# One scaling of the FFN input over all columns, two small copies moved to POOL, and ScalarE's pT copy ahead of its v copies

## The chip, the cores and the metric

The kernel runs on one core of a Trainium2 chip. The metric is the device time of one execution in microseconds; each kernel is run several times and the median is given. The engines are TensorE (PE in the profile, with its weight loads as PEld), VectorE (DVE), ScalarE (ACT), GpSimd (POOL) and SyncE (SP), which here only issues DMAs. Each runs its own list of instructions in order, and they wait for each other on semaphores.

## What is computed

Two transformer-like layers on x of 2048 tokens by 128 channels. In each, an attention and an FFN read the same layer-normed input and both are added to x.

```
x  = L0_attn_x                                  # 1 x 2048 x 128
xn = layernorm(x)
x  = x + attn0(xn) + ffn0(xn)
xn = layernorm(x)
x  = x + attn1(xn) + expert_ffn(xn)

attn0: 16 heads of 64 over 4 key/value heads, rmsnorm on q and k, ALiBi bias,
       each token sees itself and the 64 tokens before it
ffn0:  xf = layernorm(xn)*gamma_ln + beta_ln;  g = max|xf| over everything
       xq = clip(xf*128/g, -(128-1e-5), 128-1e-5);  w_q = ternary(weight), beta = mean|weight|
       y  = (xq @ w_q) * (g*beta/128)
attn1: 16 heads of 8, full softmax over the 2048 tokens
expert_ffn: one of 8 experts (here picked once), 128 -> 512 -> 128
```

The number g is a maximum over all 2048 tokens, so no tile of xq can be scaled before the whole layer norm of ffn0 is done.

## The kernel before

The 2048 tokens are 16 tiles of 128. After a prologue (layer norms, transposes, weights) comes a software pipeline over the tiles, written out by hand for each engine as `step(t, u)`, with `u = t % 2` and `v = 1 - u` choosing one of two buffers. `has(t, n)` means that tile t-n exists in this step. Steps 0 to 3 and the last ones are written out, those between are a loop of two steps a turn. A step does tile t's projections and scores, tile t-1's softmax end, transposed probabilities and values, and tile t-2's output projection, its second layer norm and the second layer's q, k and v. Behind the pipeline stands the second layer's attention, 256 us and on, in which VectorE takes row maxima (L860) and ScalarE exponentials (L582); its first pieces are woven into steps 16 and 17 by `early`.

The order of each engine's work inside a step is as follows.

* TensorE: `project(t)` (q at L1144, k at L1148, v at L1149); `project_out(t-2)` (L1208 on the attention values, L1209 on the FFN input `ffx`); the transposed probabilities of tile t-1, first half (L1175); first half of the scores of tile t (L1163), behind `k_copied`; first half of the values of t-1 (L1193), behind both copies of pT; the second halves of the same; between them the transpose of xn1 (L1266) and the second layer's projections (L1275).
* ScalarE: three copies of v (L600, L601 and a shared copy helper whose line is L479); its half of pT (`copy_pT(t-1, 0)`, L479); its half of y; the second half of pT; xn1T (L627); then 16 exponentials (L564) of tile t with three small copies between them. It is signalled `exp_done` after 8 and after 16.
* VectorE: q copy (L889); two copies of the new keys from PSUM (L893, L894); the copy of the old keys (L897), which are the second block of the tile before, from the other buffer; `ffn_input(t-1)` (L808, L811); the reciprocal of the second half of tile t-1 (L848); x1 (L907); its half of pT (L854); statistics; bias (L823) and row maxima (L839) of tile t; xn1 (L931); y (L946); the remainders `rem` (L966); the reciprocal of the first half of tile t (L848).
* POOL: the inverse root for xn1 (L350); `window(t+1)` (L383), a copy of 128 columns made as an addition of zero; normalising the first half of tile t by the reciprocals (L414, two operations); the bf16 parts of the remainders (L423, L426); normalising the second half (L414).

The FFN input of a tile is two operations, the second one waiting for the first:

```
dve.tensor_scalar(ffx[:, u, 0, :], xfT[:, tok(t)], fsc[:, 8:9], LIM, ALU.mult,
                  ALU.min).then_inc(ffx_step, 1)
dve.wait_ge(ffx_step, t + 1)
dve.tensor_scalar(ffx[:, u, 1, :], ffx[:, u, 0, :], -LIM, fsc[:, 9:10], ALU.max,
                  ALU.mult).then_inc(ffx_ready, 1)
```

`fsc` holds the scales as one column per partition; they are known only at the end of VectorE's step 1 (`ffn_scales`), so tile 0's input is made there and the others one a step. `ternary` in step 1 makes the weights of the same product (L751 to L763).

Of the kernel before, what the change touches and what calls it, by code (L numbers as in the profile page):

```python
# [8 lines left out]
ALU = mybir.AluOpType  # L9
# [3 lines left out]
P = 128  # L13
C = 128
# [38 lines left out]
def two_layers(nc, x, wq, wk, wv, wo, q_norm_w, k_norm_w, ffn_w, ln_gamma, ln_beta,  # L53
# [6 lines left out]
    with ExitStack() as ctx:  # L60
        def sb(name, shape, dt=F32):
            return ctx.enter_context(nc.sbuf_tensor(name, shape, dt))

        def sem(name):
            return ctx.enter_context(nc.semaphore(name))
# [52 lines left out]
        ks = sb("ks", [P, 2, 2, 2, P])  # L118
        vs = sb("vs", [P, 2, 2, 2 * C])
        win = sb("win", [C, 2, P])  # L120
        ffx = sb("ffx", [C, 2, 2, P])
        sp = sb("sp", [P, 2, 16, P])
        z0 = sb("z0", [P, 2, 3, 16])
        pTs = sb("pTs", [P, 2, 8, P])
# [57 lines left out]
            sem("p1_ready"), sem("rem_ready"), sem("p2_ready"), sem("split_ready"))  # L182
        scr_w = [sem("scr_w0"), sem("scr_w1")]
        kst_in, kst_tail, scr_tail = sem("kst_in"), sem("kst_tail"), sem("scr_tail")
        ffx_step = sem("ffx_step")
        gate_step, gate_pe, exp_in, exp2_in = sem("gate_step"), sem("gate_pe"), sem("exp_in"), sem("exp2_in")
        q_in = [sem("q_in0"), sem("q_in1")]
        l_scores, l_max, l_slots = sem("l_scores"), sem("l_max"), sem("l_slots")
# [18 lines left out]
        def has(t, lag=0):  # L207

            return not isinstance(t, int) or 0 <= t - lag < T
# [123 lines left out]
        def _(pool):  # L333
# [42 lines left out]
            def window(t, u):  # L376
# [4 lines left out]
                if later(t, 1):  # L381
                    pool.wait_ge(kv_done, t - 1)
                pool.tensor_tensor(win[:, u, :], xnT[:, tok(t)], cst[:, 3:4].broadcast_to([P, P]),  # L383
                                   ALU.add).then_inc(win_ready, 1)

            rstd_a(0)
            rstd_b(0)
            rstd_a(1)
# [11 lines left out]
            def step(t, u):  # L400
                v = 1 - u
                if has(t, 2):

                    pool.wait_ge(mv_ready, (t - 1) * 2)
                    power(rstd3[:, u:u + 1], mv3[:, u, 1:2], 0, 1).then_inc(rstd_ready, 1)
                if has(t, -1) and (not isinstance(t, int) or t + 1 < T):
                    window(t + 1, v)

                def normalize(h):

                    pool.wait_ge(rz_ready, t * 2 + h + 1)
                    for r in (0, 1):
                        hs = slice(8 * h + 4 * r, 8 * h + 4 * r + 4)
                        pool.tensor_tensor(sp[:, u, hs, :], sp[:, u, hs, :],  # L414
                                           z0[:, u, 2, hs].unsqueeze(2).broadcast_to([P, 4, P]),
                                           ALU.mult).then_inc(probs_ready, 1)

                if has(t):
                    normalize(0)
                if has(t, 2):  # L420

                    pool.wait_ge(rem_ready, t - 1)
                    pool.tensor_tensor(parts[:, u, 1], rem[:, u], cst[:, 3:4].unsqueeze(2).broadcast_to([P, 2, P]),  # L423
                                       ALU.add).then_inc(p2_ready, 1)
                    pool.wait_ge(p2_ready, t - 1)
                    pool.tensor_tensor(parts[:, u, 2], rem[:, u], parts[:, u, 1],  # L426
                                       ALU.subtract).then_inc(split_ready, 1)
                if has(t):
                    normalize(1)
# [47 lines left out]
        def _(act):  # L477
# [112 lines left out]
            def step(t, u):  # L590
                v = 1 - u
                early(t, T, 0)
                early(t, T + 1, 5, 6)
                if has(t):
                    act.wait_ge(kv_done, t + 1)
                    if later(t, 1):
# [10 lines left out]
                if isinstance(t, int) and t == 0:  # L607
# [1 line left out]
                    over_rms(2)  # L609
                    over_rms(3)  # L610
                    over_rms_T(2)
                if has(t, 1):
                    copy_pT(t - 1, 0)
                early(t, T, 1)
                if has(t, 1):

# [77 lines left out]
        def _(dve):  # L694
# [106 lines left out]
                dve.tensor_tensor(fsc[:, 9:10], fsc[:, 13:14], fsc[:, 10:11], ALU.mult).then_inc(fsc_ready, 1)  # L801
                dve.wait_ge(fsc_ready, 4)

            def ffn_input(t, u):

                if later(t, 1):
                    dve.wait_ge(x1_done, t - 1)
                dve.tensor_scalar(ffx[:, u, 0, :], xfT[:, tok(t)], fsc[:, 8:9], LIM, ALU.mult,  # L808
                                  ALU.min).then_inc(ffx_step, 1)
                dve.wait_ge(ffx_step, t + 1)  # L810
                dve.tensor_scalar(ffx[:, u, 1, :], ffx[:, u, 0, :], -LIM, fsc[:, 9:10], ALU.max,  # L811
                                  ALU.mult).then_inc(ffx_ready, 1)

            def add_bias(t, u, h):

# [65 lines left out]
            def step(t, u):  # L881
# [3 lines left out]
                if has(t):  # L885
# [5 lines left out]

                    kv = ps[:, 2, 0:2 * P].rearrange("p (j n) -> p j n", j=2)
                    dve.tensor_copy(ks[:, u, :, 1, :], kv)  # L893
                    own = dve.tensor_copy(ks[:, u, :, 0, 0:BLK], kv[:, :, 0:BLK])  # L894
                    if later(t):
                        dve.wait_ge(k_copied, t)
                        dve.tensor_copy(ks[:, u, :, 0, BLK:P], ks[:, v, :, 1, BLK:P]).then_inc(k_copied, 1)  # L897
                    else:
                        own.then_inc(k_copied, 1)
                if has(t, 1) and not (isinstance(t, int) and t == 1):  # L900
                    ffn_input(t - 1, v)
                if has(t, 1):
                    reciprocal(t - 1, v, 1)
                if has(t, 2):
# [50 lines left out]
                    dve.tensor_scalar(dmax[:], ident[:], fsc[:, 5:6], None, ALU.mult).then_inc(amax_ready, 1)  # L955
                if isinstance(t, int) and t == 1:
                    ffn_scales()
                    ffn_input(0, 0)
                early(t, T, 4)
                if has(t, 2):  # L960

# [71 lines left out]
        def _(pe):  # L1033
# [119 lines left out]
            def scores(t, u, h):  # L1153

                pe.wait_ge(q_copied, t + 1)
                pe.wait_ge(k_copied, t + 1)
                if h:
                    pe.wait_ge(v_copied, t + 1)
                for b in range(2):
# [39 lines left out]
            def project_out(t, u):  # L1199
# [6 lines left out]
                    pe.wait_ge(tern_step, 6)  # L1206
                for j in range(CH):
                    pe.matmul(ps[:, 7, 0:C], yTs[:, u, j, :], woT[:, j, :], start=(j == 0), stop=False)  # L1208
                pe.matmul(ps[:, 7, 0:C], ffx[:, u, 1, :], tern[:], start=False, stop=True).then_inc(x1_done, 1)  # L1209

            def score_half(turn, b):
                h, c = turn
# [209 lines left out]
```

## Time and profile before

| what | value |
|---|---|
| median of 3 runs | 870.18 us (869.54 to 870.62) |
| the profiled execution | 871.28 us, span 869.5 us |
| PE busy | 618.4 us (71%) |
| DVE busy | 816.6 us (94%) |
| ACT busy | 790.0 us (91%) |
| POOL busy | 185.5 us (21%) |
| mean granted TensorE clock | 0.644 |

The span is the time from the first to the last instruction; the rest of the execution's time lies around it. Busy shares are means over stages with different limits: the pipeline of the first layer (about 36 to 260 us) and the attention of the second (from there to the end) have to be read apart. A time in a row is a start counted from the beginning of the span. The clock is that of TensorE, 1.00 for 2.4 GHz and 0.50 for 1.2 GHz.

### The profile page before, as it was taken

Reading aid. Unit: us, or ns where it says so; the run is one execution under the profiler, and the core shown is the slowest. Engines: PE = TensorE matmul, PEld = TensorE weight load, DVE = VectorE, ACT = ScalarE, POOL = GpSimd, SP = SyncE. Lnnn points to the kernel's source line nnn. Section 1 sums busy time; section 2 is a strip of 40 time slices with the busy share of each in tenths; the row PEclk is TensorE's granted clock in tenths of the full one; section 3 lists DMA queues with packets and bytes.
Section 4 is the critical chain, followed back from the end, with each engine's and each line's share of the span. In section 5 each row is a group of like instructions: output and inputs, shape, how many; then the busy total and the mean of one; then the engine's idle time right before and its main releaser. Section 6 shows DMA issues by size and latency. Waiting matters only on the chain.

```text
span 869.5 us, 13631 instructions
## 1 busy us (share of the span) xinstructions
PE 618.4 (71%) x3257; PEld 316.3 (36%) x3257; DVE 816.6 (94%) x1163; ACT 790.0 (91%) x1868; POOL 185.5 (21%) x242
## 2 busy tenths in 40 slices
PE   5679999999976666667666576666667666675764
PEld 4668877877853221212112121211212122121211
DVE  6769998998987999999999999999999999999996
ACT  3777877877877999999999999999999999999997
POOL 4425445445431211010101101011010101101010
PEclk9989999999995555555555555555555555555555
DMA  6000022041524100000000000000000000000000
GB/s 176 2 1 13 17 49 43 14 64 27 57 38 86 24 1 21 12 9 21 0 21 0 21 12 9 21 0 21 9 12 12 9 21 0 21 12 9 21 0 6
DMA packets 58996, 19.84 MB, mean 23 GB/s; under 512 B 48988, under 2 KB 58593, under 8 KB 58849
## 3 DMA queue, kind: packets, MB, share of 16 engines
q1 hardware_dynamic: 58976, 19.62, 11.1%
q8 instruction: 8, 0.13, 0.1%
q14 instruction: 12, 0.09, 0.0%
HBM read 13.84 MB, written 5.77 MB: 23 GB/s over the span
## 4 chain that ended last, share of the span: by engine, by line
ACT 44%; issue 30%; PE 12%; DVE 10%; SPq 1%; POOL 1%; DMA 1%; ACTq 1%; DVEq 0%; POOLq 0%
ACT ps L582 29%; ACT sp L564 9%; DVE lnm L860 6%; PE ps L1215 2%; PE ps L1193 2%; PE ps L1175 2%; PE ps L1163 2%; ACT xkT L673 2%; ACT pTs L479 1%; PE ps L1208 1%; DVE yTs L732 1%; PE ps L1144 1%; ACT vs L479 1%; DVE st L704 1%; ACT parts L646 1%
## 5 line engine op out<-in xcount | busy, mean ns | idle before, releaser
L860 DVE TENSOR_REDUCE lnm<-ps 128x1024 f32 (+1 forms) x512 | 586.8, 1212 | 6.0 <-PE ps L1215 5.2
L582 ACT ACTIVATE ps<-ps,lnm 128x1024 f32<-128x1024 f32 x512 | 557.7, 1092 | 5.7 <-DVE lnm L860 1.9
L1215 PE MATMUL ps<-kst,qst 48*128 48x512 bf16 x1024 | 303.2, 602 | 175.2 <-ACT ps L582 170.0
L1215 PEld LDWEIGHTS ps<-kst,qst 48*128 48x128 bf16 x1024 | 52.2, 101 | 406.1 <-ACT ps L582 376.5
L582 ACT ACTIVATION_READ_ACCUMULATOR ps<-ps,lnm (+1 forms) x512 | 102.4, 200 | 0.0
L448 POOL TENSOR_TENSOR fT<-fT,lnm 128x32 f32<-128x32 f32 x16 | 3.9, 246 | 458.3 <-ACT ps L582 458.3
L564 ACT ACTIVATE sp<-sp,z 128x128 f32<-128x128 f32 x256 | 99.0, 394 | 1.7 <-DVE z L839 1.5
L414 POOL TENSOR_TENSOR sp<-sp,z 128x512 f32<-128x512 f32 x64 | 65.3, 1041 | 120.0 <-DVE z L848 120.0
L1317 PE MATMUL ps<-xkT 128*128 128x128 f32 x128 | 39.1, 461 | 15.6 <-ACT ps L582 15.6
L564 ACT ACTIVATION_READ_ACCUMULATOR sp<-sp,z 128x1 f32 x256 | 49.6, 194 | 0.0
L350 POOL TENSOR_TENSOR fT<-fT,cst 128x16 f32<-128x16 f32 x15 | 43.6, 2908 | 1.2
L823 DVE TENSOR_TENSOR sp<-ps,biasm 128x512 f32<-128x512 f32 x64 | 41.0, 682 | 1.7 <-PE ps L1163 1.3
L1193 PE MATMUL ps<-pTs,vs 128*64 128x256 f32 x256 | 34.7, 390 | 10.4 <-ACT pTs L479 10.4
L1317 PEld LDWEIGHTS ps<-xkT 128*128 128x128 f32 x128 | 29.7, 322 | 31.7 <-ACT ps L582 31.2
L839 DVE TENSOR_REDUCE z<-sp 128x8 f32<-128x1024 f32 x32 | 38.7, 1209 | 0.1
L1163 PE MATMUL ps<-ks,qs 64*128 64x128 f32 x512 | 37.7, 288 | 0.7 <-DVE ks L894 0.2
L1308 PE MATMUL ps<-xn1T,xkT 128*128 (+1 forms) x128 | 37.2, 446 | 0.3 <-DMA c1T<-in_L_ffn_b 0.3
L1175 PE MATMUL ps<-ident,sp 128*128 128x128 f32 x256 | 35.9, 283 | 0.1
L1208 PE MATMUL ps<-woT,yTs 128*128 128x128 f32 x256 | 34.3, 292 | 1.9 <-DVE rem L966 1.8
L1208 PEld LDWEIGHTS ps<-woT,yTs 128*128 128x128 f32 x256 | 33.6, 207 | 3.9 <-issue 3.2
L1144 PE MATMUL ps<-xqf,wqT 128*128 (+1 forms) x256 | 33.0, 282 | 2.3 <-DVE yTs L732 1.6
L1163 PEld LDWEIGHTS ps<-ks,qs 64*128 64x128 f32 x512 | 31.9, 191 | 6.3 <-issue 6.3
(161 smaller groups left out, 657.9 us busy)
## 6 DMA issues: line engine op xcount, KB each, us to landing
qst<-scr_q SPq DMA_DIRECT2D x64, 96.0 KB, 2.4
scr_k<-parts SPq DMA_DIRECT2D x16, 96.0 KB, 1.9
scr_q<-parts SPq DMA_DIRECT2D x16, 96.0 KB, 2.0
kst<-scr_k SPq DMA_DIRECT2D x3, 384.0 KB
xs<-in_L_attn_x SPq DMA_DIRECT2D x4, 256.0 KB, 3.3
biasm<-in_alibi SPq DMA_DIRECT2D x1, 1024.0 KB, 5.4
scr_q<-parts SPq DMA_DIRECT2D x16, 64.0 KB, 1.8
out<-x SPq DMA_DIRECT2D x16, 64.0 KB, 1.6
```

Of the source, the lines that this page charges most:

```text
L350: return pool.tensor_tensor(o, i, cst[:, col:col + 1].broadcast_to([P, n]), ALU.pow)
L414: pool.tensor_tensor(sp[:, u, hs, :], sp[:, u, hs, :], z0[:, u, 2, hs].unsqueeze(2).broadcast_to([P, 4, P]), ALU.mult).then_inc(probs_read ...
L564: last = act.activation(sp[:, u, s, :], sp[:, u, s, :], ACT.Exp, bias=z0[:, u, 0, s:s + 1], accum_out=z0[:, u, 1, s:s + 1])
L582: act.activation(bank(b, 2), bank(b, 2), ACT.Exp, bias=col(lnm), accum_out=col(lz)).then_inc(l_slots, 1)
L860: dve.tensor_reduce(lnm[:, bass.ds(t, 1), i:i + 1].rearrange("p a b -> p (a b)"), bank(b, 2), AX.X, ALU.max, negate=True).then_inc(l_max, 1)
L1144: last = pe.matmul(qv[:, j // 4, j % 4 // 2, j % 2], wqT[:, j, :], xqT[:, tok(t)], start=True, stop=True)
L1163: last = pe.matmul(ps[:, 2 * h + r, (2 * b + a) * P:(2 * b + a + 1) * P], qs[rr, u, 4 * h + 2 * a + b, :], ks[rr, u, h, b, :], start=True, ...
L1175: last = pe.transpose(ps[:, 4 + r, s * P:(s + 1) * P], sp[:, u, 8 * h + 4 * r + s, :], ident[:])
L1193: last = pe.matmul(ps[r * HD:(r + 1) * HD, 6, b * 256:(b + 1) * 256], vs[:, u, b, g * HD:(g + 1) * HD], pTs[:, h, 4 * r + 2 * b:4 * r + 2 ...
L1208: pe.matmul(ps[:, 7, 0:C], yTs[:, u, j, :], woT[:, j, :], start=(j == 0), stop=False)
L1215: last = pe.matmul(ps[:, b + n, :], qst[rows, h, :], kst[rows, c, h, :], start=True, stop=True)
L1317: last = pe.matmul(ps[:, 2 * (AT["CD"[g]] % BUFS), 0:C], hT[:, f, :], w2e[:, f, :], start=(n == 0), stop=(n == 1))
```

## The change

The FFN input is scaled and limited over all 2048 columns at once, in place in `xfT`, at the end of VectorE's step 1. POOL then copies a tile of it into `ffx` each step, and POOL copies the old keys of the next tile (`key_window`); both stand behind its window copy and ahead of normalising. TensorE waits for a new semaphore `kb_ready` before the scores. ScalarE's `copy_pT(t-1, 0)` moves from behind the v copies to ahead of them.

```
+            def ffn_input(t, u):            # POOL
+
+                if isinstance(t, int) and t == 0:
+                    pool.wait_ge(ffx_step, 2)
+                if later(t, 1):
+                    pool.wait_ge(x1_done, t - 1)
+                pool.tensor_tensor(ffx[:, u, :], xfT[:, tok(t)], cst[:, 3:4].broadcast_to([P, P]),
+                                   ALU.add).then_inc(ffx_ready, 1)
+
+            def key_window(t, u):
+
+                pool.wait_ge(k_copied, t)
+                if later(t, 1):
+                    pool.wait_ge(scores_done, (t - 1) * 2)
+                pool.tensor_tensor(ks[:, u, :, 0, BLK:P], ks[:, 1 - u, :, 1, BLK:P],
+                                   cst[:, 3:4].unsqueeze(2).broadcast_to([P, 2, BLK]), ALU.add).then_inc(kb_ready, 1)
...
+                if has(t, -1) and (not isinstance(t, int) or t + 1 < T):
+                    key_window(t + 1, v)
+                if has(t, 1):
+                    ffn_input(t - 1, v)
                 if has(t):
                     normalize(0)
...
                 early(t, T + 1, 5, 6)
+                if has(t, 1):
+                    copy_pT(t - 1, 0)
                 if has(t):
                     act.wait_ge(kv_done, t + 1)
...
                     over_rms_T(2)
-                if has(t, 1):
-                    copy_pT(t - 1, 0)
...
-            def ffn_input(t, u):
-
-                if later(t, 1):
-                    dve.wait_ge(x1_done, t - 1)
-                dve.tensor_scalar(ffx[:, u, 0, :], xfT[:, tok(t)], fsc[:, 8:9], LIM, ALU.mult,
-                                  ALU.min).then_inc(ffx_step, 1)
-                dve.wait_ge(ffx_step, t + 1)
-                dve.tensor_scalar(ffx[:, u, 1, :], ffx[:, u, 0, :], -LIM, fsc[:, 9:10], ALU.max,
-                                  ALU.mult).then_inc(ffx_ready, 1)
+            def ffn_inputs():
+
+                dve.tensor_scalar(xfT, xfT, fsc[:, 8:9], LIM, ALU.mult, ALU.min).then_inc(ffx_step, 1)
+                dve.wait_ge(ffx_step, 1)
+                dve.tensor_scalar(xfT, xfT, -LIM, fsc[:, 9:10], ALU.max, ALU.mult).then_inc(ffx_step, 1)
...
                     dve.tensor_copy(ks[:, u, :, 1, :], kv)
-                    own = dve.tensor_copy(ks[:, u, :, 0, 0:BLK], kv[:, :, 0:BLK])
-                    if later(t):
-                        dve.wait_ge(k_copied, t)
-                        dve.tensor_copy(ks[:, u, :, 0, BLK:P], ks[:, v, :, 1, BLK:P]).then_inc(k_copied, 1)
-                    else:
-                        own.then_inc(k_copied, 1)
-                if has(t, 1) and not (isinstance(t, int) and t == 1):
-                    ffn_input(t - 1, v)
+                    dve.tensor_copy(ks[:, u, :, 0, 0:BLK], kv[:, :, 0:BLK]).then_inc(k_copied, 1)
...
                     ffn_scales()
-                    ffn_input(0, 0)
+                    ffn_inputs()
...
                 pe.wait_ge(k_copied, t + 1)
+                if later(t):
+                    pe.wait_ge(kb_ready, t)
...
-                pe.matmul(ps[:, 7, 0:C], ffx[:, u, 1, :], tern[:], start=False, stop=True).then_inc(x1_done, 1)
+                pe.matmul(ps[:, 7, 0:C], ffx[:, u, :], tern[:], start=False, stop=True).then_inc(x1_done, 1)
```

## Rows read from the trace of the kernel before

**Rows 1.** Busy time of each engine in three stretches: us, each engine's busy us, clock, DMA.

```profile
84.99:239.88 154.89, 148.07 (x1333) 123.01 (x1333) 141.80 (x289) 123.00 (x516) 74.65 (x97) 1.00 0.25 40
...
245.00:250.00 5.00, 3.17 (x18) 2.58 (x18) 4.33 (x8) 5.00 (x26) 1.65 (x2) 0.77 0.00 0
...
400.00:869.00 469.00, 301.96 (x1025) 96.24 (x1025) 460.11 (x461) 460.43 (x855) 50.02 (x64) 0.50 0.05 12
```

**Rows 2.** The chain that ended last, inside one step: start us, us, what.

```profile
199.90 0.41 ACT vs L479
...
200.34 0.61 ACT pTs L479
```

**Rows 3.** ScalarE in order of time: start us, us, line, what, idle before.

```profile
191.81 0.28 ACT L627 ACTIVATE xn1T<-ps 128x128 f32 x1 [0.86 <-PE ps L1266]
...
196.08 0.20 ACT L564 ACTIVATION_READ_ACCUMULATOR sp<-sp,z 128x1 f32 x1
...
199.16 0.20 ACT L564 ACTIVATION_READ_ACCUMULATOR sp<-sp,z 128x1 f32 x1
...
200.34 0.60 ACT L479 ACTIVATE pTs<-ps 128x512 f32<-128x512 f32 x1
...
202.36 0.60 ACT L479 ACTIVATE yTs<-ps 128x512 f32<-128x512 f32 x1 [1.42 <-PE ps L1193]
```

**Rows 4.** VectorE in order of time, one step.

```profile
185.36 0.56 DVE L897 COPY ks<-ks 128x128 f32<-128x128 f32 x1
...
187.17 0.19 DVE L848 RECIPROCAL z<-z 128x8 f32<-128x8 f32 x1
...
187.43 0.68 DVE L854 COPY pTs<-ps 128x512 f32<-128x512 f32 x1
...
190.14 0.34 DVE L931 TENSOR_SCALAR xn<-x,mv,rstd 128x128 f32 x1
...
196.41 0.20 DVE L848 RECIPROCAL z<-z 128x8 f32<-128x8 f32 x1 [0.64 <-ACT sp L564]
```

**Rows 5.** TensorE in order of time, one step.

```profile
185.43 1.12 PE L1175 MATMUL ps<-ident,sp 128*128 128x128 f32 x8
...
188.21 1.08 PE L1193 MATMUL ps<-pTs,vs 128*64 128x256 f32 x8 [0.57 <-ACT pTs L479]
...
201.16 1.08 PE L1193 MATMUL ps<-pTs,vs 128*64 128x256 f32 x8 [0.47 <-ACT pTs L479]
```

**Rows 6.** POOL in order of time, one step.

```profile
183.80 2.04 POOL L414 TENSOR_TENSOR sp<-sp,z 128x512 f32<-128x512 f32 x2 [6.34 <-DVE z L848]
...
189.95 0.40 POOL L383 TENSOR_TENSOR win<-xnT,cst 128x128 f32<-128x128 f32 x1
```

**Rows 7.** Groups of VectorE operations, 0 to 80 us: count, busy us, mean ns.

```profile
L811 DVE TENSOR_SCALAR ffx<-ffx,fsc 128x128 f32<-128x128 f32 x2 | 0.6, 285 | 0.1
...
L763 DVE TENSOR_SCALAR tern<-tern 128x128 f32<-128x128 f32 x1 | 0.2, 227 | 0.0
...
L755 DVE TENSOR_SCALAR fsc<-fsc 128x1 f32<-128x1 f32 x1 | 0.2, 154 | 0.0
```

**Rows 8.** VectorE in order of time, step 1 of the pipeline.

```profile
61.90 0.69 DVE L854 COPY pTs<-ps 128x512 f32<-128x512 f32 x1 [0.41 <-PE ps L1175]
...
67.27 0.29 DVE L808 TENSOR_SCALAR ffx<-xqf,fsc 128x128 f32<-128x128 f32 x1
...
67.79 0.20 DVE L848 RECIPROCAL z<-z 128x8 f32<-128x8 f32 x1
```

**Rows 9.** POOL in order of time, end of step 1.

```profile
68.06 2.04 POOL L414 TENSOR_TENSOR sp<-sp,z 128x512 f32<-128x512 f32 x2 [8.12 <-DVE z L848]
```

**Rows 10.** TensorE in order of time, steps 2 and 16.

```profile
68.18 2.02 PE L1208 MATMUL ps<-woT,yTs 128*128 128x128 f32 x16
...
72.32 1.08 PE L1193 MATMUL ps<-pTs,vs 128*64 128x256 f32 x8
...
247.58 3.63 PE L1208 MATMUL ps<-woT,yTs 128*128 128x128 f32 x16 [1.83 <-DVE rem L966]
```

More of the change, by code:

```diff
@@ L120, in two_layers @@
         win = sb("win", [C, 2, P])
-        ffx = sb("ffx", [C, 2, 2, P])
+        ffx = sb("ffx", [C, 2, P])
         sp = sb("sp", [P, 2, 16, P])
@@ L184, in two_layers @@
         kst_in, kst_tail, scr_tail = sem("kst_in"), sem("kst_tail"), sem("scr_tail")
-        ffx_step = sem("ffx_step")
+        ffx_step, kb_ready = sem("ffx_step"), sem("kb_ready")
         gate_step, gate_pe, exp_in, exp2_in = sem("gate_step"), sem("gate_pe"), sem("exp_in"), sem("exp2_in")
```

## The prediction

> **What bounds the kernel now.** I began with busy time by stretch [rows 1]. From 400 us on VectorE and ScalarE are each busy 98% of the time on second-layer work that the edit does not touch, so that part is taken as fixed. What can move is the first-layer pipeline. Twelve of its steps, from the value matmuls of step 3 (84.99 us) to those of step 15 (239.88 us), take 154.89 us: 12.91 us a step. In them TensorE is busy 148.07 us, at full clock, so at least 12.34 us a step even if it never waited.
>
> Next the chain that ended last, to see what passes the work on [rows 2]: ScalarE's last v copy, its pT copy, then TensorE's value matmuls. Then each engine in order of time. A ScalarE step [rows 3]: the xn1 copy starts at 191.81; the exponentials end at 199.16+0.20=199.36; the three v copies fill the time to 200.34; the pT copy ends at 200.94; the matmuls that use it start at 201.16 [rows 5]. From such matmuls (188.21) to the next xn1 copy (191.81) is 3.60. So the ScalarE cycle is (201.16-191.81)+3.60=12.95: the step. The v copies cost 0.98 of it, and behind the pT copy ScalarE waits 1.42 us for `y_done` (the row at 202.36). That is where the v copies will fit.
>
> VectorE has a second chain of the same length [rows 4]. Its half of pT is copied from 187.43, as late as ScalarE's, because the old-keys copy and the two FFN operations stand in front (185.36 to the reciprocal at 187.17, 1.81 us). In front of the value matmuls TensorE is idle 0.57 us [rows 5]. Both copies feed that one wait: moving only one of them would give almost nothing.
>
> **The change, part by part.** *Steady steps.* VectorE loses 1.81 us ahead of the reciprocal of the second half, and now waits for ScalarE's exponentials there. The row at 196.08 ends at 196.28 and the first-half reciprocal starts at 196.41 [rows 3, 4], so a reciprocal follows its exponentials by 0.13. Reciprocal to pT copy is 187.43-187.17=0.26, pT copy to value matmuls 188.21-187.43=0.78. The new longest chain: 7.55 (191.81 to 199.36) +0.13+0.26+0.78+3.60=12.32 us. ScalarE's own pT copy can start at 199.4 instead of 200.34 and is no longer last. The v copies then end about 0.6+1.0=1.6 us after 199.4, near the time of the value matmuls; ScalarE's y copy is due 1.1 us after these start, and TensorE needs `v_copied` only for the second half of the scores, after the values and the second transposes, 2 us later. So they are hidden, with about 1 us to spare; without that cover they would cost their 0.98 again.
>
> TensorE's floor of 12.34 is as high as the new chain. I take 12.33 a step. Over the 13 intervals from step 2 (72.32) to step 15 (239.88), now 167.56 us, the new time is 13x12.33=160.3: **-7.3 us**. Bounds: 12.27 a step (the idle time gone and the modelled tail of 0.07 in front of it too) gives -8.1; 12.45 (some waits stay, since TensorE, the pT chain and POOL's normalising all meet at 12.3) gives -5.7.
>
> *POOL's two copies.* Their nearest row is the window copy, same width and form, 0.40 us [rows 6]. They run behind it at about 190.4 to 191.2; POOL is then idle until the next normalising (6.34 us ahead of the pair at 183.80). So they cost nothing; `kb_ready` comes several us before the scores that want it, and what is queued behind them (normalising the first half) is not late. POOL's DMAs: none; SyncE's queue is not touched. Without that cover they would delay the probabilities by 0.8 us a step. TensorE's and POOL's waits for the new semaphores are for long finished work, 0 to 0.1 us.
>
> VectorE operations that take POOL's access: the old-keys copy at 185.36 lasts 0.56 and ends at 185.92; POOL's normalising pair ends at 183.80+2.04=185.84 [rows 4, 6]. The same copy alone took less, as the fill shows for the like operation at 0.227 [rows 7]. So such an operation waits for the POOL instruction that is running and no more. VectorE's xn1 operation (190.14, 0.34) ends at 190.48, right behind POOL's window copy (190.35), and POOL now gets two more copies there; see the slower rival. The Trainium skill ("SBUF — State Buffer", "Who interferes with whom") states an exclusive lock on the port pair that VectorE and POOL share: who issues first holds it for the whole instruction, the other fully blocks. By that rule the sum stays as it is if VectorE gets its turn between two POOL copies, and becomes the slower rival's if it does not.
>
> *The fill: one scaling over 2048 columns.* At step 1 the two wide operations stand in VectorE's queue ahead of the reciprocal of tile 1, and POOL's copy and `project_out(0)` wait for them. Their price is in no row. From below: the constant-operand form takes 0.227 for 128 columns and a one-column one 0.154 [rows 7], 0.575 ns a column, so 2048 columns take 1.33, and 1.39 with the 0.06 that a per-partition operand adds. From above: L811's 0.285 against 0.154 read as all slope, 1.03 ns a column, is 2.27. I take 1.39, because L811's excess over the constant form, 0.285-0.227=0.06, is what one per-partition operand can add at any width. Two are 2.8 us in place of 0.52 (67.27 to 67.79, [rows 8]): +2.3. The Trainium skill ("VectorE: DVE Perf Modes", the perf-mode tier table) gives 1.227 us for an fp32 tensor_scalar of this size in SBUF; by that the pair would cost 2.5.
>
> Against it, at step 1 ScalarE's pT copy no longer stands behind the v copies, and VectorE reaches this place 0.3 us earlier (0.2 to 0.4: its wait there is 0.41 [rows 8], less what a POOL copy between the ternary operations may take). So the second wide operation ends at 67.8+2.3-0.3=69.8; POOL, which started 0.27 behind the reciprocal before (67.79 to 68.06, [rows 8, 9]), copies until 70.45; `project_out(0)`, which waits for `ffx_ready` in front of its first matmul, starts near 70.55 instead of 68.18 [rows 10]. Its length, the transposes and the scores follow as before, and POOL's 2.04 of normalising is done by 72.5, under them. **+2.4 us** at full clock. But TensorE then sits idle from about 67.9 (68.18 less 0.3) to 70.55, some 2.7 us. In the profile a wait of 1.83 us (row at 247.58) is followed by half clock (0.77 granted in 245 to 250, [rows 1, 10]), and the same 16 matmuls take 3.63 there instead of the 2.02 of the row at 68.18; with what follows them I put it at +1.7, an estimate. I count half of that: fill **+3.3 us**, between +2.4 and +4.1; at the upper price of the wide operations 1.8 more.
>
> *Tail.* Step 16 drops the two FFN operations, but TensorE there waits for `rem` (1.83 us) and then runs at half clock; the early scores of layer two fill VectorE. 0 us, at best -0.4.
>
> **Sum.** -7.3+3.3+0=-4.0 us. Against the profiled execution, 869.5 us of span in 871.28, that is 865.5 in 867.3. The median of the runs is 870.18, 1.1 under the profiled one, so 866.2.
>
> **Rivals.** (a) *The wide operations run at one column per beat*, 2.27 each. For it: 0.285 fits that slope. Against: the 0.227 row. -7.3+3.3+1.8=-2.2: 868.0. (b) *Another chain holds the step near 12.6*, such as POOL's normalising ahead of the probability transposes: the pair of 2.04 starts behind the first-half reciprocal and ends (185.84) 0.4 us after those transposes began (185.43), and the second half of them waits for its second part [rows 5, 6]. For it: TensorE has no spare time to absorb it. Against: that reciprocal moves with the xn1 copy, as everything else. 13x12.6=163.8: -3.8+3.3=-0.5: 869.7, no change that can be told. (c) *Slower: VectorE's xn1 operation waits for all three POOL copies* rather than one, 0.8 us a step. Behind it in VectorE's queue stand the second half of pT and the row maxima, and ScalarE's exponentials wait for these: 13.1 us a step, 13x13.1=170.3, +2.7+3.3=+6.0: 876.2. It turns the sign once it costs over 0.3 us a step (4.0/13). Against: the copy at 185.36 waited for one POOL instruction though another followed at once. The Trainium skill's page "SBUF — State Buffer" ("Who interferes with whom") lets issue order decide who blocks, so it does not exclude this case. (d) *The wide operations stay hidden and the clock stays up*: fill +1.5 or so, steps at 12.27: 863.6 to 864.5.
>
> **Chances.** Forecast 0.58; (a) 0.13; (b) 0.14; (c) 0.09; (d) 0.06. Range 863.6 to 870.0: from (d) to (b), leaving out (c) and what of (b) is worse. A change under 0.2% (1.7 us) can't be told from none here. Faster: the forecast, (d) and (a): 0.77. Same 0.14. Slower 0.09.
>
> **What the profile after would show.** Value matmuls 12.3 us apart from step 2 to 15; no idle time before them or under 0.15; VectorE's reciprocal of the second half now waiting for ScalarE; v copies behind pT with a shorter wait before the y copy; two 0.4 us POOL copies behind the window copy; two wide operations of about 1.3 us near 67 us and the values of step 2 near 74.7 to 76 instead of 72.32. I am wrong if the step is still over 12.6, if the wide pair takes over 4 us, or if xn1 takes longer than the 0.34 that it takes now.

## The result and the profile after

| | before | after |
|---|---|---|
| median, us (range, runs) | 870.31 (869.53 to 870.82, 14) | 868.31 (866.49 to 870.35, 14) |
| ratio, 95% interval | | 0.9979 [0.9972, 0.9986] |
| profiled execution, span, us | 871.28, 869.5 | 869.37, 867.6 |
| values of step 2 start at | 72.32 | 75.87 |
| values of step 15 start at | 239.88 | 238.10 |
| values of step 16 start at | 253.16 | 250.97 |
| step inside VectorE's and POOL's loops, us | 12.89 and 12.95 by turns | 12.47 and 12.55 by turns |
| VectorE busy, POOL busy, us | 816.6, 185.5 | 798.1, 195.6 |

The kernel became faster by 2.0 us, half of what was forecast. The two traces split it at the starts of the value matmuls: fill +3.55; steps 2 to 15, 162.23 us where there were 167.56, -5.33; step 15 to 16, 12.87 where there were 13.28, -0.41; all behind that 616.63 against 616.34, +0.3. The sum is -1.9, the difference of the spans.

Busy time by stretch in the kernel after, to be laid beside [rows 1] (us, busy us of TensorE, its weight loads, VectorE, ScalarE, POOL, the clock, DMA):

```profile
87.99:238.10 150.11, 147.90 (x1334) 122.83 (x1333) 125.06 (x253) 123.01 (x517) 82.50 (x121) 1.00 0.25 41
245.00:250.00 5.00, 3.34 (x26) 2.90 (x26) 3.93 (x9) 5.00 (x25) 3.25 (x5) 1.00 0.00 0
400.00:867.00 467.00, 300.03 (x1022) 94.92 (x1021) 458.51 (x459) 458.84 (x852) 49.95 (x64) 0.50 0.05 12
```

VectorE lost 16.7 us of work over the twelve steps and POOL gained 7.9, but the stretch shortened by only 4.8. The second layer stayed as it was, 98% busy on both engines.

TensorE in order of time, answering to [rows 5] and [rows 10] (start us, us, line, what, idle before and who ended it):

```profile
70.09 3.18 PE L1220 MATMUL ps<-woT,yTs 128*128 128x128 f32 x16 [2.55 <-POOL ffx L392]
...
75.87 1.08 PE L1205 MATMUL ps<-pTs,vs 128*64 128x256 f32 x8
...
188.05 1.08 PE L1205 MATMUL ps<-pTs,vs 128*64 128x256 f32 x8
...
198.26 1.12 PE L1187 MATMUL ps<-ident,sp 128*128 128x128 f32 x8
...
200.60 1.08 PE L1205 MATMUL ps<-pTs,vs 128*64 128x256 f32 x8
...
245.91 2.02 PE L1220 MATMUL ps<-woT,yTs 128*128 128x128 f32 x16 [1.85 <-DVE rem L976]
```

The 0.57 us of idle time before the value matmuls is gone, and the step is still 12.55. So it is no longer one wait of TensorE that shows the bound. The other engines have to be followed round. VectorE, first the fill [rows 8], then a step [rows 4]:

```profile
66.75 1.29 DVE L827 TENSOR_SCALAR xqf<-xqf,fsc 128x2048 f32<-128x2048 f32 x1
68.07 1.28 DVE L829 TENSOR_SCALAR xqf<-xqf,fsc 128x2048 f32<-128x2048 f32 x1
69.27 0.20 DVE L865 RECIPROCAL z<-z 128x8 f32<-128x8 f32 x1
...
190.07 0.35 DVE L941 TENSOR_SCALAR xn<-x,mv,rstd 128x128 f32 x1
...
190.95 1.20 DVE L856 TENSOR_REDUCE z<-sp 128x8 f32<-128x1024 f32 x1
...
196.34 0.20 DVE L865 RECIPROCAL z<-z 128x8 f32<-128x8 f32 x1 [0.63 <-ACT sp L585]
...
199.44 0.20 DVE L865 RECIPROCAL z<-z 128x8 f32<-128x8 f32 x1 [0.73 <-ACT sp L585]
199.61 0.29 DVE L917 TENSOR_TENSOR x<-xs,ps 128x128 f32 x1
199.82 0.68 DVE L871 COPY pTs<-ps 128x512 f32<-128x512 f32 x1
...
201.20 1.29 DVE L840 TENSOR_TENSOR sp<-ps,biasm 128x512 f32<-128x512 f32 x2
202.58 0.36 DVE L941 TENSOR_SCALAR xn<-x,mv,rstd 128x128 f32 x1
```

POOL, fill and one step [rows 6, 9]:

```profile
69.44 0.40 POOL L392 TENSOR_TENSOR ffx<-xqf,cst 128x128 f32<-128x128 f32 x1 [9.27 <-DVE xqf L829]
...
189.94 0.41 POOL L383 TENSOR_TENSOR win<-xnT,cst 128x128 f32<-128x128 f32 x1
...
196.62 2.04 POOL L431 TENSOR_TENSOR sp<-sp,z 128x512 f32<-128x512 f32 x2 [5.57 <-DVE z L865]
198.62 0.61 POOL L444 TENSOR_TENSOR parts<-rem,cst 128x256 bf16<-128x256 f32 x1
199.31 0.67 POOL L447 TENSOR_TENSOR parts<-rem,parts 128x256 bf16<-128x256 f32 x1
199.95 2.03 POOL L431 TENSOR_TENSOR sp<-sp,z 128x512 f32<-128x512 f32 x2
201.94 0.54 POOL L350 TENSOR_TENSOR rstd<-mv,cst 128x1 f32<-128x1 f32 x1
```

ScalarE [rows 3]:

```profile
191.67 0.28 ACT L648 ACTIVATE xn1T<-ps 128x128 f32 x1 [0.85 <-PE ps L1278]
191.96 0.20 ACT L648 ACTIVATION_READ_ACCUMULATOR xn1T<-ps  x1
192.27 0.40 ACT L585 ACTIVATE sp<-sp,z 128x128 f32<-128x128 f32 x1
...
199.10 0.19 ACT L585 ACTIVATION_READ_ACCUMULATOR sp<-sp,z 128x1 f32 x1
199.49 0.60 ACT L500 ACTIVATE pTs<-ps 128x512 f32<-128x512 f32 x1 [0.20 <-PE ps L1187]
...
200.63 0.41 ACT L500 ACTIVATE vs<-vs 64x256 f32<-64x256 f32 x1
201.80 0.60 ACT L500 ACTIVATE yTs<-ps 128x512 f32<-128x512 f32 x1 [0.76 <-PE ps L1205]
```

Two loops can be read from these rows. **The predicted one:** xn1 copy 191.67 to the end of the exponentials 199.29 is 7.62, to the reciprocal 0.15, to the pT copy 0.38, to the values 0.78, and from values to the next xn1 copy 3.62 (188.05 to 191.67): 12.55. The other step of the turn has 3.61+7.59+0.13+0.37+0.78=12.48. The term that is clearly off is reciprocal to pT copy, 0.38 where it was 0.26; the exponentials' term is a little longer too, 7.59 and 7.62 where it was 7.55. **A second one through POOL:** first-half reciprocal 196.34, +0.28 to normalising, then without a gap normalising, two split operations, normalising and inverse root, 5.86 us, to 202.48; xn1 at 202.58. VectorE's bias additions had ended at 202.49, and xn1 follows them by 0.09 (by 0.13 at 190.07), where in the kernel before it followed by 0.04. So xn1 waits for POOL, though by little. Behind xn1 stand VectorE's pT copy and row maxima (2.08 to the end of these), the first exponential 0.12 later (192.15 to 192.27; ScalarE's own xn1 copy ends at 192.16, so the two loops nearly meet here, and e4 tells them apart), 3.95 of exponentials and 0.12 to the next first-half reciprocal: 0.28+5.86+0.10+2.08+0.12+3.95+0.12=12.51, the mean step. Before, POOL still waited 0.27 us for the second reciprocal in the middle of that series; now it waits nowhere in it.

### The profile page after: what moved, and what is told of

It reads as the page before. It is cut to its first block, busy times and chain, and to the rows that moved or that the text cites. A ratio compares the mean times of both kernels' runs of the same rounds, so it can differ in the third digit from the quotient of the medians.

```text
span 867.6 us, 13643 instructions
## 1 busy us (share of the span) xinstructions
PE 617.7 (71%) x3257; PEld 315.0 (36%) x3257; DVE 798.1 (92%) x1118; ACT 789.4 (91%) x1868; POOL 195.6 (23%) x273
## 4 chain that ended last, share of the span: by engine, by line
ACT 39%; issue 27%; PE 22%; DVE 8%; POOL 1%; SPq 1%; DMA 1%; ACTq 1%; DVEq 0%; POOLq 0%
ACT ps L603 34%; DVE lnm L877 4%; PE ps L1154 3%; PE ps L1175 3%; PE ps L1205 3%; PE ps L1220 3%; PE ps L1187 3%; ACT xkT L694 2%; PE ps L1287 1%; ACT sp L585 1%; PE ps L1227 1%; DVE yTs L753 1%; PE ps L1158 1%; PE ps L1159 1%; DVE st L725 1%
## 5 line engine op out<-in xcount | busy, mean ns | idle before, releaser
L1154 PEld LDWEIGHTS ps<-xqf,wqT 128*128 128x128 f32 x256 | 30.8, 197 | 6.7 <-issue 6.5
```

What stands on the lines that cost most here:

```text
L1154: last = pe.matmul(qv[:, j // 4, j % 4 // 2, j % 2], wqT[:, j, :], xqT[:, tok(t)], start=True, stop=True)
```

## The experiments

Each run was timed against the kernel before. "Steps" are the distances of the value matmuls inside the loops, where nothing else is said. "After" is the changed kernel and "before" the kernel before. The profiled execution of after (869.37) lies 1.06 us over its median, so a sum made from two traces is to be compared with the profiled executions, not with the medians.

**e1: pT copy behind v again.** After, with ScalarE's old order.

```
                 early(t, T + 1, 5, 6)
-                if has(t, 1):
-                    copy_pT(t - 1, 0)
...
                     over_rms_T(2)
+                if has(t, 1):
+                    copy_pT(t - 1, 0)
```

> The changed kernel with ScalarE's v copies put back ahead of its pT copy; everything else as changed. Theory A (two chains of 12.9 us, one through ScalarE's v copies and one through VectorE, fed the same wait of TensorE, so both had to be cut): the step goes back to 12.9 to 13.0 us instead of 12.5, the time to about 868.3+13x0.42=873.8. Rival R (in the changed kernel POOL alone sets the step, whatever ScalarE's order): the step stays 12.5, 868.3.

Measured 872.22 us (870.94 to 873.93), ratio 1.0027 [1.0016, 1.0038]. Every step inside the loops is 12.74, under the 12.9 to 13.0 of theory A, and ScalarE's pT copy is last again:

```profile
189.87 0.60 ACT L500 ACTIVATE pTs<-ps 128x512 f32<-128x512 f32 x1
...
190.52 1.08 PE L1205 MATMUL ps<-pTs,vs 128*64 128x256 f32 x8 [0.46 <-ACT pTs L500]
```

The order is worth 0.23 us a step inside the loops, 3.2 over the 13 intervals (165.43 against 162.23), with 0.4 more in step 16: less than the 0.98 us of the v copies, because other loops stand close below. Here the values start 0.65 us after ScalarE's pT copy starts (189.87 to 190.52); in the kernel before it was 0.82 (200.34 to 201.16, [rows 3, 5]), because VectorE's copy ended later still (201.06 against 200.94). So ScalarE's own loop was 12.74 to 12.8 and not 12.95. With the parts of the change other than this order, the 13 intervals are 2.1 us shorter than before (165.43 against 167.56), the fill is 3.7 longer, and the kernel is slower than before.

**e2: ScalarE's order alone.** Before, with only this order changed.

```
                 early(t, T + 1, 5, 6)
+                if has(t, 1):
+                    copy_pT(t - 1, 0)
...
-                if has(t, 1):
-                    copy_pT(t - 1, 0)
```

> The kernel before with ScalarE's pT copy moved ahead of the v copies and nothing else. Theory A: VectorE's half of pT is still as late, the step stays 12.9 us, 870.3 within 0.7. Rival R2 (ScalarE's copy was the one that TensorE waited for, and the VectorE part of the edit gave nothing): the step falls to 12.5 and the time by 5 us, to 865.

Measured 870.08 (869.54 to 872.76), ratio 1.0003 [0.9994, 1.0013]; steps 12.88 and 12.94, and the values still wait 0.46 to 0.57 us. The two copies do feed one wait: ScalarE's half moved by itself gives nothing.

**e3: POOL's split operations later.** After, with the bf16 parts of a tile made in the next step, behind the copies, where POOL is idle. `split` holds the two operations L444 and L447.

```
+                if not isinstance(t, int) or 3 <= t <= T:
+                    split(t - 2, v)
                 if has(t):
                     normalize(0)
-                if has(t, 2):
-                    pool.wait_ge(rem_ready, t - 1)
...
+                if isinstance(t, int) and t >= T:
+                    split(t - 1, u)
                 if has(t):
                     normalize(1)
```

> The changed kernel with POOL's two split operations (0.61 and 0.67 us) taken from between its two normalisings and done in the next step, behind the FFN copy, where POOL is idle 5.6 us. Theory P (the step of 12.5 is POOL's loop: first-half reciprocal, normalising, split, normalising, inverse root, then xn1, second half of pT and row maxima on VectorE, exponentials on ScalarE): the inverse root is no longer last, the next loop (second-half reciprocal, x1, pT, bias, row maxima, exponentials) has 0.1 us less, so steps of 12.35 to 12.45 and 0.7 to 2 us less than the changed kernel: 866.3 to 867.6. Rival T (TensorE's own stream inside the loops is the floor): the step stays 12.5 and the time 868.3.

Measured 870.76 (869.54 to 871.79), ratio 1.0010 [1.0000, 1.0019]; steps 12.61 and 12.66, worse than after. POOL's loop was opened (it waits 1.07 us in the middle again), but something new closed. VectorE, then POOL, at the same place:

```profile
190.26 0.56 DVE L946 TENSOR_SCALAR xn<-x,mv,rstd 128x128 f32 x1
```

```profile
189.98 0.40 POOL L383 TENSOR_TENSOR win<-xnT,cst 128x128 f32<-128x128 f32 x1
190.33 0.40 POOL L400 TENSOR_TENSOR ks<-ks,cst 128x128 f32<-128x128 f32 x1
```

xn1 takes 0.56 instead of 0.35 and ends at 190.82, behind the second of POOL's copies (190.73). 0.21 on top of 12.42 is the 12.63 that was measured. The steps were forecast at 12.35 to 12.45. So something like the slower rival's mechanism exists, once xn1 begins 0.28 us into the window copy. In the kernel after it begins 0.13 into it (189.94 to 190.07) and takes 0.35, and that is no delay: with no POOL copy running (e8) it takes 0.34 too. The Trainium skill ("SBUF — State Buffer", "Who interferes with whom") has the engine that issues first hold the shared ports for its whole instruction. The run here agrees with that in so far as xn1 ends 0.09 behind the second copy; the kernel after does not, as its xn1 begins during a POOL copy and is not held. What decides between the two is not shown, and POOL's spans in the profile are rough. The 0.21 us is this case's price.

**e4: a copy inside POOL's loop.** After, with a fourth copy of 0.40 us (0.36 from start to start) between split and second normalising.

```
+                if has(t):
+                    pool.tensor_tensor(dum[:, u, :], xnT[:, tok(t)], cst[:, 3:4].broadcast_to([P, P]), ALU.add)
                 if has(t):
                     normalize(1)
```

> The changed kernel with one more POOL copy of 128 columns (0.36 us from start to start) between the split and the second normalising; it writes a tile that nothing reads. Theory P: it stands in the loop, every step from 3 on is 0.36 us longer, 12.87 us, and the time about 4.5 us more, 872.8. Rival T (TensorE sets the step, POOL has room): under 0.1 us a step, 868.3 to 869.5.

Measured 873.58 (872.81 to 874.58), ratio 1.0038 [1.0024, 1.0053]; steps 12.82 and 12.90. The mean rose by 0.35, the whole of the added 0.36:

```profile
202.93 0.40 POOL L451 TENSOR_TENSOR dum<-xnT,cst 128x128 f32<-128x128 f32 x1
203.28 2.04 POOL L432 TENSOR_TENSOR sp<-sp,z 128x512 f32<-128x512 f32 x2
```

VectorE's xn1 now follows the bias additions by 0.43 to 0.49 instead of 0.09 to 0.13. Work on an engine that is busy 23% of the span, and 55% of these twelve steps (82.50 of 150.11 us), went one to one into the step. That shows that POOL's loop sets it.

**e5: the same copy where POOL is idle.**

```
                     ffn_input(t - 1, v)
                 if has(t):
+                    pool.tensor_tensor(dum[:, u, :], xnT[:, tok(t)], cst[:, 3:4].broadcast_to([P, P]), ALU.add)
                     normalize(0)
```

> The changed kernel with one more POOL copy of 128 columns (0.36 us) behind the FFN copy, where POOL is idle 5.6 us a step. Theory P (only what stands in POOL's loop between the first-half reciprocal and the inverse root counts): steps stay 12.5 and the time 868.3 within 1. Rival C (VectorE's xn1 waits for every POOL copy behind the window copy, the slower rival of the prediction): 0.36 us a step more, 12.87, and 872.8.

Measured 869.00 (867.94 to 871.73), ratio 0.9991 [0.9981, 1.0001]; steps 12.46 and 12.55, as in after, with the wait before normalising 5.21 instead of 5.57. The copies there are free, and xn1 does not wait for a queue of them as a whole. The median lies 0.7 us over after's, inside the scatter of both.

**e6: scales and wide pair earlier.** After, with the sums, the scales and both wide operations in a wait that VectorE has in step 1, ahead of the reciprocal of tile 0's second half.

```
+                if isinstance(t, int) and t == 1:
+                    sums()
+                    ffn_scales()
+                    ffn_inputs()
                 if has(t, 1):
                     reciprocal(t - 1, v, 1)
...
-                if isinstance(t, int) and t == 1:
-                    ffn_scales()
-                    ffn_inputs()
```

> The changed kernel with the sums, the scales and the two wide operations moved ahead of the reciprocal of tile 0's second half in VectorE's step 1, where it is idle 4.18 us. Theory F (the fill costs 3.55 us because POOL's copy, project_out(0) and the reciprocal of tile 1 wait for the wide pair at the end of step 1): the value matmuls of step 2 come near 71.6 instead of 75.9, the steps stay 12.5, and the time is 4 us less: 864.3. Rival G (the fill is late because of TensorE's half clock and other waits): at most 1 us less, 867.3.

Measured 865.05 (864.95 to 866.05), ratio 0.9943 [0.9926, 0.9959]; steps unchanged.

```profile
67.52 1.95 PE L1225 MATMUL ps<-woT,yTs 128*128 128x128 f32 x16
...
71.58 1.08 PE L1210 MATMUL ps<-pTs,vs 128*64 128x256 f32 x8
```

`project_out(0)` starts without a wait and takes 1.95 us at full clock in place of 3.18, and the values of step 2 start 4.29 us earlier, 0.74 earlier than in the kernel before. The fill's price was the place of the wide pair. This version gains 0.6% on the kernel before.

**e7: keys and order, FFN input left on VectorE.** Before, with `key_window` on POOL and ScalarE's new order.

```
+                if has(t, -1) and (not isinstance(t, int) or t + 1 < T):
+                    key_window(t + 1, v)
...
-                    if later(t):
-                        dve.wait_ge(k_copied, t)
-                        dve.tensor_copy(ks[:, u, :, 0, BLK:P], ks[:, v, :, 1, BLK:P]).then_inc(k_copied, 1)
```

> The kernel before with two of the three edits: the old keys copied by POOL and pT copied ahead of v on ScalarE; the FFN input stays two narrow operations a tile on VectorE. Theory P: taking about 0.5 us off VectorE is enough to leave POOL's loop or one near it last, steps of 12.5 to 12.6, and without the wide pair the fill of the kernel before, so 870.3-13x0.35=865.8. Rival V (VectorE's FFN pair, 0.8 to 1.4 us ahead of the reciprocal, still holds the step): steps of 12.7 to 12.9, 867.7 to 870.

Measured 866.77 (866.35 to 866.83), ratio 0.9958 [0.9941, 0.9974]: faster than the whole change, and between the times of the two theories. The steps alternate, 12.40 and 12.99, mean 12.69, so rival V holds in every second step. In the long one the two FFN operations wait for POOL's split operations, which run from 195.50 and 196.19:

```profile
195.50 0.69 DVE L818 TENSOR_SCALAR ffx<-xqf,fsc 128x128 f32 x1
196.23 0.71 DVE L821 TENSOR_SCALAR ffx<-ffx,fsc 128x128 f32<-128x128 f32 x1
```

They are operations of 0.29 us in [rows 7, 8]. The kernel before has them at 0.65 and 0.71 in such a step as well (from 185.84 and 186.53), so part of the 1.81 us that the change took off VectorE was waiting for POOL. Against after, the steps cost 1.8 us more over the 13 intervals (164.01 against 162.23) and the fill 4.2 us less (values of step 2 at 71.68).

**e8: split late, and POOL's copies held behind xn1.** e3 plus one wait.

```
+                if has(t, 2):
+                    pool.wait_ge(xn1_ready, t - 1)
                 if has(t, -1) and (not isinstance(t, int) or t + 1 < T):
                     window(t + 1, v)
```

> The run with the split operations moved behind the FFN copy (12.63 us a step, where VectorE's xn1 took 0.55 instead of 0.35 us because it began while POOL went from its window copy to the next), and POOL now waits for xn1 before its window, key, FFN and split operations. Theory L (two loops stand close: POOL's of 12.51, and VectorE's through the second-half reciprocal, x1, pT, bias, xn1, pT, row maxima, exponentials, 12.42 plus what xn1 waits for POOL's access): xn1 is back at 0.34, steps of 12.40 to 12.45, time 0.8 to 1.5 us under the changed kernel, 867. Rival T (TensorE's stream in the loop is the floor at 12.5): 12.5 and 868.3.

Measured 870.48 (868.00 to 870.95), ratio 0.9997 [0.9987, 1.0008]; steps 12.41 and 12.45, xn1 0.34. Both POOL causes are gone, and 12.43 is what is left. The 1.05 us that the steps gain go in step 16, which takes 14.14 instead of 12.87:

```profile
245.38 1.03 PE L1234 MATMUL ps<-kst,qst 48*128 48x512 bf16 x4 [2.75 <-DMA qst<-scr_q]
```

The late parts reach the second layer's scores late, over a DMA. So the step was forecast rightly, and the time (867) was not: the profiled execution was 869.86, 0.5 over that of after.

**e9: FFN moved, old keys back on VectorE.** After, with the lines of e7's diff the other way round.

> The changed kernel with the old keys copied by VectorE again (0.5 to 0.6 us a step, ahead of the reciprocal for which it now waits 0.7 to 1.1 us) and no key copy on POOL; the FFN scaling at once and ScalarE's order as changed. Theory P: that copy fits into the wait, POOL's loop of 12.51 stays last, so 12.5 a step and 868.3 within 1: moving the keys gave nothing beside the FFN part. Rival V (each VectorE operation taken off the path counts): 12.6 to 12.8 a step, 869.5 to 872.

Measured 870.00 (866.00 to 870.37), ratio 0.9985 [0.9975, 0.9996]; steps 12.47 and 12.56. The time was forecast at 868.3 within 1; the median is 0.7 beyond that, and in the profiled execution the values of step 2 start 0.85 later than in after (76.72). Beside the FFN move, the key move gives the steps nothing: the copy lies where VectorE would wait for the exponentials (one of its two reciprocals a turn still waits, 0.67 us).

**e10: e8 with VectorE's loop written out.**

```
-            tiles(dve, step, 2)
+            for t in range(T + 2):
+                step(t, t % 2)
```

> The run in which POOL's split is late and its copies wait for xn1 (12.43 a step), with VectorE's loop of twelve steps written out, so that no address of it comes from a loop register; all other engines keep their loops. Theory U (behind its wait, VectorE's x1 operation with its register addresses starts 0.17 and not 0.12 us after the reciprocal, and pT 0.21 and not 0.15 after that: 0.11 us that the sum took at 0.26 instead of 0.38): the two gaps are 0.12 and 0.15 again and steps 12.30 to 12.36, 1.2 us less than that run, 869.3. Rival T (TensorE's stream, 12.3 to 12.4 inside its loop, is next): gaps as in U, but steps of 12.38 to 12.43. Rival W (a wait costs this in any code): gaps of 0.38 and 12.43 as before.

Measured 866.41 (865.63 to 867.95), ratio 0.9960 [0.9945, 0.9975]; every step from 4 on 12.20, where 12.30 to 12.36 was expected. VectorE's instructions and their order are the same as in e8, only their addresses and the counts that they wait for no longer come from a loop register, and no branch ends a turn. ScalarE, then VectorE:

```profile
189.16 0.28 ACT L655 ACTIVATE xn1T<-ps 128x128 f32 x1 [0.85 <-PE ps L1286]
...
196.47 0.20 ACT L592 ACTIVATION_READ_ACCUMULATOR sp<-sp,z 128x1 f32 x1
```

```profile
196.71 0.20 DVE L872 RECIPROCAL z<-z 128x8 f32<-128x8 f32 x1 [1.25 <-ACT sp L592]
196.82 0.23 DVE L924 TENSOR_TENSOR x<-xs,ps 128x128 f32<-128x128 f32 x1
196.98 0.68 DVE L878 COPY pTs<-ps 128x512 f32<-128x512 f32 x1
```

Reciprocal to pT copy is 0.27, the prediction's value. The step came out 0.10 to 0.16 lower than expected, because a second distance fell as well: the reciprocal starts 0.04 after its exponentials end (196.67 to 196.71), where it took 0.12 to 0.15 in the loop. The predicted loop now adds up to the step: 7.51 (189.16 to 196.67) +0.04+0.27+0.78+3.60 (185.56 to 189.16) =12.20. The time is 4.1 us under e8's, 2.7 of it in the 13 intervals and 1.4 in step 16. TensorE, in steps 3 and 12:

```profile
86.93 1.16 PE L1183 MATMUL ps<-ks,qs 64*128 64x128 f32 x16
88.03 1.08 PE L1213 MATMUL ps<-pTs,vs 128*64 128x256 f32 x8
...
185.56 1.08 PE L1213 MATMUL ps<-pTs,vs 128*64 128x256 f32 x8
...
196.60 1.16 PE L1183 MATMUL ps<-ks,qs 64*128 64x128 f32 x16
197.76 1.08 PE L1213 MATMUL ps<-pTs,vs 128*64 128x256 f32 x8
```

From scores to values it takes 1.10 us in step 3 and 1.16 in step 12, and the values still start 0.78 after VectorE's pT copy. The rest of the step is as long in both: from the values of step 2 to those of step 3 it is 12.12 (75.91 to 88.03), 11.02 without that stretch, and 12.20 less 1.16 is 11.04. So TensorE still waits a little for the copy, although no idle time is marked, and the predicted loop, not TensorE's own work, holds the step at 12.20.

**e11: e6, and the late split up to tile 11 only.** POOL's steps from 12 on are written out with the split in its old place, so that the tail keeps its time.

```
+                if not isinstance(t, int) or 2 <= t < 12:
+                    pool.wait_ge(xn1_ready, t - 1)
...
+                if not isinstance(t, int) or 3 <= t <= 12:
+                    split(t - 2, v)
```

> A version meant to be fast: the changed kernel with the scales and the wide pair in VectorE's idle time of step 1, and POOL's split operations late and its copies behind xn1 up to step 11 only, so that the last query reads are not late (TensorE waited 2.75 us for them where all were late). Theory P: fill as in the early-scales run (865.05), 8 steps 0.08 us shorter: 864.4, no wait for the query reads. Rival: the written-out POOL steps or the changed order cost as much as they give: 865.0 to 866.

Measured 864.61 (864.07 to 866.34), ratio 0.9938 [0.9924, 0.9951]; steps 12.43, later 12.62, 12.55, 12.48. Of the 0.6 us that the steps gain on e6, step 16 (13.37 against 12.86) takes 0.5. Not to be told from e6.

**e12: e11 with VectorE's loop written out**, by the same edit as e10.

> The same with VectorE's loop written out as well. Theory U: 0.11 us a step less in the steps in which POOL's loop is open (4 to 11), 0.9 us: 863.5. Rival T (TensorE next): 0 to 0.4 us: 864.2.

Measured 862.16 (860.97 to 862.40), ratio 0.9902 [0.9887, 0.9917]: the fastest of all, 8.4 us under the kernel before as timed beside it (870.58) and 6 under after. The forecast was 863.5 (theory U). Steps are 12.20 to step 13 and 12.42 behind, where the split is in POOL's loop again. As in e10, the step fell by more than the 0.11 that was expected. Busy time by stretch, 84 to 218 us (TensorE's is the 133.91):

```profile
84.00:218.00 134.00, 133.91 (x1223) 112.42 (x1219) 111.70 (x231) 112.23 (x473) 76.80 (x112) 1.00 0.20 37
```

## Where the prediction was right and where it failed

The sign and the places were right, and the time lies inside the range (863.6 to 870.0). The size was not: -2.0 us instead of -4.0. The prediction named three signs of being wrong: a step over 12.6, a wide pair over 4 us, xn1 longer than 0.34. They came out at 12.48, 2.6 and 0.35, so they were set too far off to catch this miss.

* **The steady step failed: 12.33 forecast, 12.48 measured over the 13 intervals (12.51 inside the loops).** The term -7.3 came out as -5.33, outside its own bounds (-8.1 to -5.7), and makes 1.9 of the 2.1 us by which the time was missed. The step had two parts, and both fell. First, "reciprocal to pT copy 0.26" was read where VectorE did not wait in front of the reciprocal. Behind its new wait for the exponentials it is 0.38 inside the loop. e10, which changes only the loop's form, brings it back to 0.27, and the kernel after has 0.27 behind the same wait in step 3, which is written out ahead of the loop:

```profile
86.93 0.20 DVE L865 RECIPROCAL z<-z 128x8 f32<-128x8 f32 x1 [1.25 <-ACT sp L585]
...
87.20 0.68 DVE L871 COPY pTs<-ps 128x512 f32<-128x512 f32 x1
```

  Second, POOL's series was not summed as a loop. e4 shows that it holds the step (+0.36 gives +0.35), e8 that without it the step is 12.43 and not 12.51. So of the 0.19 by which the loops' step is above 12.32, about 0.11 belongs to the first and 0.08 to the second, which shows in the exponentials' term: 7.54 in e8, 7.59 and 7.62 in the kernel after.
* **TensorE's floor was too high.** 12.34 was busy time divided by steps; it happened to stand beside the chain's 12.32 and so seemed to confirm it. TensorE runs the steps in 12.20 in e10 and e12, and in 12.12 from the values of step 2 to those of step 3 in the kernel after (75.87 to 87.99).
* **ScalarE's cycle was not a second chain of the same length.** The 12.95 counted 0.17 us in which TensorE, behind ScalarE's copy, still waited for VectorE's; e1 shows 12.74. It did not touch the sum.
* **Rival (b)** named POOL's normalising and 12.6. The engine is the right one, the path is not: it was to hold the step through the probability transposes, but these end at 199.38 in the kernel after, ahead of VectorE's pT copy at 199.82. POOL holds the step through the inverse root and xn1. The rival was set aside with "that reciprocal moves with the xn1 copy, as everything else", which is true of the start of the series but says nothing of its length, 5.86 us, which had 0.27 to spare before. Its size was over-estimated.
* **Rival (c)** was not there: xn1 takes 0.35 in the loops. e3 shows a part of it, 0.21 us for one POOL copy, and e5 that a longer row of copies adds nothing. The prediction placed xn1's end right behind the window copy, as if xn1 had waited for it; but 0.34 is what xn1 takes with no copy running (e8).
* **Rival (a)** gave nearly the measured time, 868.0, for a reason that is false. The wide operations took 1.29 and 1.28, so 1.39 was a little high. The Trainium skill ("VectorE: DVE Perf Modes", the perf-mode tier table) has 1.227 for this size; the trace is 0.06 above.
* **The fill's sum was right, partly by luck:** +3.55 against +3.3. `project_out(0)` started at 70.09, 1.91 later than before where 2.37 was forecast. From there to the values it took 5.78 us instead of 4.14, 1.64 more, where the prediction had put the slow clock at 1.7 and counted half of it. The two misses nearly cancel. It was slow as forecast, 3.18 us instead of 2.02 behind 2.55 us of idle time, at a granted clock of 0.83 in 70 to 80 us (the third number from the end):

```profile
70.00:80.00 10.00, 9.91 (x83) 8.46 (x83) 6.43 (x15) 3.35 (x9) 5.47 (x8) 0.83 0.01 2
```

  e6 takes it all away.
* **Both pT copies feed one wait:** right, by e2. "Moving only one of them would give almost nothing" holds for ScalarE's; with VectorE's moved and ScalarE's left, e1 has 2.1 of the 5.3 us of the 13 intervals. The v copies are hidden: ScalarE still waits 0.76 us ahead of its y copy.
* **Tail:** 0 forecast, -0.1 measured (-0.41 in step 16, at full clock this time as the row at 245.91 shows, +0.3 behind it).

Three things stay open. What decides whether VectorE's xn1 is held by a POOL copy that is running (e3) or not (the kernel after) is not shown. Single times of the kernel after scatter over 3.9 us, those of before over 1.3; that more or less of its fill falls into the low clock is possible and was not tested. Why step 16 varies between 12.73 and 14.14 over these kernels is known only for the DMA wait of e8.

## What to carry to other kernels

When a wait is taken away, go round every loop that passes through the place, also over engines whose busy share is small, and write down what each has to spare in one step; the smallest of them bounds the gain, not the wait. Intervals between instructions of one engine may be carried over only if that engine stays as far ahead or behind as it was: in looped code, VectorE paid 0.38 us behind a wait for what took 0.26 without one. A one-time operation belongs in an engine's idle time, and its place cost more here (4.3 us) than its length (2.6 us).

## What the runs showed that was not expected

* The loop form of VectorE's program costs time behind a wait; that it is the computing of addresses is my reading, and wait counts and branches changed with them. Reciprocal to x1 is 0.17 and x1 to pT copy 0.21 in the loop, 0.11 and 0.16 written out (e10); x1 itself lasts 0.29 and 0.23. The reciprocal itself starts 0.12 to 0.15 after its exponentials in the loop and 0.04 written out. Together that is 0.20 of the 0.23 by which the step fell, 12.43 to 12.20.
* VectorE's xn1, 0.34 us with no POOL copy running, took 0.35 when it began 0.13 us into a POOL copy, and 0.56 when it began 0.28 into it, ending behind the next copy. In e7 two operations of 0.29 took 0.69 and 0.71 beside POOL's split operations.
* TensorE's busy time over a step depends on who waits: 147.90 over twelve steps of after is 12.33 a step, yet e12 runs the same matmuls in 12.20. Nor does a full busy row mean that it never waits: it is busy in 133.91 of 134.00 us in e12, although from scores to values it takes 1.16 there as in e10, and 1.10 in step 3 of e10.
